# A scan and an expert layer in one kernel: blocks queued while rows are still dispatched, results gathered back by accumulating DMAs beside the block loop

**Trace summary.** How to read it: one execution, slowest core, us unless ns; L and a number is a source line. 1 busy time by engine, 2 the same in 40 slices (tenths; PEclk the granted TensorE clock), 3 DMA queues, 4 the chain that set the end, 5 groups by cost and what they waited for, 6 DMA issues and landing times.

```text
span 341.4 us, 6532 instructions
## 1 busy us (share of the span) xinstructions
PE 228.1 (67%) x1629; PEld 203.5 (60%) x1631; DVE 244.9 (72%) x887; ACT 207.2 (61%) x513; POOL 167.9 (49%) x176
## 2 busy tenths in 40 slices
PE   0343333564910817999999999999999999984000
PEld 0233333532400217999998999899999999983000
DVE  0655777756759503688998998889898999874364
ACT  0433333437799603778887888788887888873000
POOL 8327787777978710044444344444443444445200
PEclk9999999996985675999999999999999999997555
DMA  5911244441830145779886988598859987874399
GB/s 141 304 54 51 80 131 141 151 123 50 166 105 32 43 157 192 263 240 349 276 304 212 354 293 297 204 356 304 292 208 328 315 293 273 293 224 118 103 334 300
DMA packets 59969, 72.15 MB, mean 211 GB/s; under 512 B 12026, under 2 KB 46877, under 8 KB 59952
## 3 DMA queue, kind: packets, MB, share of 16 engines
q1 hardware_dynamic: 54624, 63.35, 56.8%
q0 software_dynamic: 4544, 8.57, 7.7%
q10 hardware_dynamic: 784, 0.05, 0.1%
HBM read 19.00 MB, written 12.79 MB: 93 GB/s over the span
## 4 chain that ended last, share of the span: by engine, by line
PE 47%; POOL 23%; issue 9%; DVE 7%; DMA 6%; ACT 3%; SPq 3%; ACTq 1%; DVEq 0%; POOLq 0%
POOL slot_rows L451 23%; PE bank L957 12%; PE bank L958 10%; PE bank L959 10%; PE bank L1002 7%; SPq L376 3%; PE bank L980 2%; PE bank L1004 2%; DMA xnT<-expert_rows 2%; DMA apar<-L_attn_a_param 2%; PE bank L1005 1%; ACT rows L576 1%; DMA expert_rows<-rows,idx 1%; PE bank L1010 1%; DVE zl L828 1%
## 5 line engine op out<-in xcount | busy, mean ns | idle before, releaser
L466 POOL DMA_INDIRECT expert_rows<-rows,idx x78 | 78.3, 1003 | 118.7 <-DVE rows L836 106.8
L451 POOL DMA_INDIRECT slot_rows<-rows,posu x64 | 79.7, 1245 | 28.6 <-issue 18.9
L957 PE MATMUL bank<-xh,w 128*128 128x256 f32 x156 | 48.9, 313 | 4.2 <-DVE xl L824 3.3
L957 PE MATMUL bank<-zh,wgs 128*128 128x256 f32 x156 | 47.4, 304 | 1.6 <-DVE zl L828 1.6
L576 ACT ACTIVATE rows<-bank,bst 128x256 f32<-128x256 f32 x78 | 32.8, 471 | 25.3 <-PE bank L959 25.3
L959 PE MATMUL bank<-xl,w 128*128 128x256 f32 x156 | 45.0, 289 | 0.0
L958 PE MATMUL bank<-xh,w 128*128 128x256 f32 x156 | 45.0, 289 | 0.0
L1002 PE MATMUL bank<-w3t,sh 128*128 x156 | 42.0, 335 | 4.0 <-DVE sl L841 2.1
L959 PE MATMUL bank<-zl,wgs 128*128 128x256 f32 x156 | 44.2, 283 | 0.0
L958 PE MATMUL bank<-zh,wgs 128*128 128x256 f32 x156 | 44.1, 283 | 0.0
L828 DVE TENSOR_TENSOR zl<-rows,zh 128x512 fp32r<-128x512 f32 x39 | 27.0, 693 | 18.9 <-ACT zh L581 18.9
(11 more groups left out here) (154 smaller groups left out, 575.0 us busy)
## 6 DMA issues: line engine op xcount, KB each, us to landing
w<-wt SPq DMA_DIRECT2D x39, 512.0 KB, 3.1
wgs<-wt SPq DMA_DIRECT2D x39, 512.0 KB
rows<-slot_rows SPq DMA_DIRECT2D x39, 133.0 KB
mult<-L_ffn_w SPq DMA_DIRECT2D x24, 128.0 KB, 3.7
rows<-L_attn_x SPq DMA_DIRECT2D x8, 256.0 KB, 6.6
mult<-L_ffn_wg SPq DMA_DIRECT2D x8, 256.0 KB, 3.7
gx<-expert_rows SPq DMA_DIRECT2D x4, 512.0 KB, 6.3
xnT<-expert_rows SPq DMA_DIRECT2D x4, 512.0 KB, 6.2
```

What stands on the lines that cost most here:

```text
L451: g.indirect_dma_start(out=slots_dram, in_=rows[:, c, :], in_offset=None, out_offset=bass.IndirectOffsetOnAxis(ap=posu[:, c, k:k + 1], axi ...
L466: g.indirect_dma_start(out=ys_dram, in_=y[:, at.slot(-3, RING), h, :], in_offset=None, out_offset=bass.IndirectOffsetOnAxis(ap=idx[:, at.s ...
L957: t.matmul(dst, w_hi, hi, start=start, stop=False)
```

**Starting point.**

| | us |
|---|---|
| three runs | 340.37, 343.66, 344.47 |
| the profiled execution, its own time | 343.52 |
| span of the profile | 341.4 |

**Computes.**

```python
# x: (4, 1024, 128); 8 experts, TOPK = 2, DFF = 256; all float32
xn = layernorm(x)
# recurrence over time, with block-diagonal gates
gate_x = sigmoid(block_diag(xn, ig_w) + ig_b); gate_a = sigmoid(block_diag(xn, ag_w) + ag_b)
log_a = -8 * gate_a * softplus(a_param); a = exp(log_a)
normed = xn * gate_x * sqrt(clip(1 - exp(2 * log_a), 1e-7))
p = clip(shifted(cumprod(a)), 1e-7)
h = p * cumsum(normed / p)
# experts
topv, topi = top_k(xn @ gate_w + gate_b, 2); probs = softmax(topv)
for e in range(8):
    we = sum(probs * (topi == e))
    z = (xn @ w1[e] + b1[e]) * (xn @ w2[e] + b2[e])
    ffn += we * (silu(z @ wg[e] + bg[e]) @ w3[e] + b3[e])
out = x + h + ffn
```

**Modification.** Which blocks exist is worked out three times, after 3, 5 and 8 routed chunks: blocks that are full by then are queued, the last time all that remain, in rounds over the experts (`enqueue`, with a matmul that spreads the table, and `table`). SyncE waits for a count (`s_ready`) that GpSimd raises when rows of queued blocks have landed, not for all rows. The scans and products `clips` and `inputs` of batches 1 to 3 move from ahead of the loop into it. Results of a block are stored by one plain DMA into the block's own place, and SyncE counts them. GpSimd, free of scattering, goes through the 8 chunks of tokens: for each it waits until the recurrence has passed and until the last block that holds one of its rows is stored (`until`), adds x by an accumulating DMA to the recurrence in SBUF, then gathers both results with accumulating indirect DMAs (4 for each of the two choices), and stores the chunk. The end phase on VectorE is gone. The recurrence runs in steps 7 to 38 of the loop, not 4 to 35.

The diff, cut to its core:

```diff
-FIRST = 4
+FIRST = 7
 LAST = FIRST + NC
+LOOPED = FIRST + NC - BODY
+
+UPDATES = (3, 5, CHUNKS)
+KNOWN = tuple(max(0, 4 * n - 7) for n in UPDATES[:-1]) + (NBLK,)
+NEWEST = (6, 4, 7)
+NEW = sum(NEWEST)
...
+        def rows_free(eng, first, end):
+
+            for n in range(first, end):
+                eng.wait_ge(s_disp[n], 16 * TOPK * CT)
+
+        def relay(pool, landed, u):
+
+            for n in range(landed, UPDATES[u]):
+                pool.wait_ge(s_disp[n], 16 * TOPK * CT)
+            if u == len(UPDATES) - 1:
+                pool.wait_ge(s_pads, 16 * (E + 1))
+            pool.wait_ge(s_table, 4 * (u + 1) + (u == len(UPDATES) - 1))
+            pool.sem_inc(s_ready, KNOWN[u] - (KNOWN[u - 1] if u else 0))
+            return UPDATES[u]
...
             sp.wait_ge(s_ball, 1)
+            sp.wait_ge(s_table, 4 * len(UPDATES) + 1)
             sp.wait_ge(s_wl, E)
-            regs = [sp.alloc_register(f"expert{n}") for n in range(BODY + 1)]
-            rows_at = [sp.alloc_register(f"base{n}") for n in range(BODY)]
-
-            def experts(first):
-                sp.reg_load(regs, eoff[0:1, bass.ds(first, BODY + 1)])
-                return [sp.snap(r, min_val=0, max_val=(E - 1) * BREC) for r in regs]
-
-            def bases(first):
-                sp.reg_load(rows_at, base_row[0:1, bass.ds(first, BODY)])
-                return [sp.snap(r, min_val=0, max_val=SLOTS) for r in rows_at]
-
-            def bring_rows(at, k, row):
+            experts = [sp.alloc_register(f"expert{n}") for n in range(2)]
...
+                sp.sem_inc(s_known, 1)
+                of_block = base_of(coming, base_row, at.plus(k), SLOTS)
+                if at.has(k - 4):
+                    sp.wait_ge(s_xl, at.plus(k - 3))
+                sp.dma_start(xg[:, i, :, :], rows_at(slots_dram, of_block)).then_inc(s_xg[i], 16)
+
+            def bring(at):
...
+                if at.has(-3):
+                    if at.static and at.plus(-3) == 0:
+                        sp.wait_ge(s_clear, 16)
+                    i = at.slot(-3, RING)
+                    to = base_of(going, base_y, at.plus(-3), (NBLK - 1) * BLK)
+                    sp.wait_ge(s_y, at.plus(-2))
+                    sp.dma_start(rows_at(ys_dram, to), y[:, i, :, :]).then_inc(s_yst[i], 16)
...
+                if at.has(-4):
+                    i = at.slot(-4, RING)
+                    sp.wait_ge(s_yst[i], at.quarter(-4) * 16 + 16)
+                    sp.sem_inc(s_stored, 1)
...
-            sp.wait_ge(s_attn, 2 * NC + 1)
-            sp.dma_start(decay[:, 0:TOK].rearrange("p (c h) -> p c h", h=P), xr).then_inc(s_xback, 16)
-
-            for i in range(RING):
-                sp.wait_ge(s_scat[i], 16 * HALVES * ((NBLK + RING - 1 - i) // RING))
-            yr = ys_dram.rearrange("(k c p) h -> p k c h", k=TOPK, p=P)
-            for g in range(YCHUNKS):
-                for k, buf in enumerate((gx, xnT)):
-                    sp.dma_start(buf[:, g * YT * P:(g + 1) * YT * P].rearrange("p (c h) -> p c h", h=P),
-                                 yr[:, k, g * YT:(g + 1) * YT, :]).then_inc(s_yin[g], 16)
-            orr = out.rearrange("b (c p) h -> p (b c) h", p=P)
-            for g in range(YCHUNKS):
-                sp.wait_ge(s_sum, g + 1)
-                sp.dma_start(orr[:, g * YT:(g + 1) * YT, :],
-                             mult[:, g * YT * P:(g + 1) * YT * P].rearrange("p (c h) -> p c h", h=P)).then_inc(s_out, 16)
-            sp.wait_ge(s_out, 16 * YCHUNKS)
+                bring_rows(At(0, j), 0)
+            steps(sp, bring, range(0, FIRST), range(LOOPED, NBLK + 4))
...
+            landed = 0
             for n in range(CHUNKS):
                 pool.wait_ge(s_route, n + 1)
                 for c in range(n * CT, (n + 1) * CT):
@@ -451,24 +487,46 @@
                         g.indirect_dma_start(out=slots_dram, in_=rows[:, c, :], in_offset=None,
                                              out_offset=bass.IndirectOffsetOnAxis(ap=posu[:, c, k:k + 1], axis=0))\
                             .then_inc(s_disp[n], 16)
-
-            scaled = pool.alloc_register("scaled")
-            pool.reg_mov(scaled, FIRST - 2)
-
-            def step(at):
-                if at.has(-3):
-                    if at.static:
-                        pool.wait_ge(s_y, at.plus(-2))
-                    else:
-                        pool.wait_ge(s_y, scaled)
-                        pool.reg_add(scaled, scaled, 1)
-                    for h in range(HALVES):
-                        g.indirect_dma_start(out=ys_dram, in_=y[:, at.slot(-3, RING), h, :], in_offset=None,
-                                             out_offset=bass.IndirectOffsetOnAxis(ap=idx[:, at.slot(-3, BODY), h:h + 1], axis=0),
-                                             bounds_check=YROWS - 1, oob_is_err=False)\
-                            .then_inc(s_scat[at.slot(-3, RING)], 16)
-
-            steps(pool, step, range(0, FIRST), range(LAST, NBLK + 3))
+                    if c == n * CT and n in UPDATES:
+                        landed = relay(pool, landed, UPDATES.index(n))
+            landed = relay(pool, landed, len(UPDATES) - 1)
+
+            xr = x.rearrange("b (c p) h -> p (b c) h", p=P)
+            orr = out.rearrange("b (c p) h -> p (b c) h", p=P)
+            acc = mult[:].rearrange("p (c h) -> p c h", h=P)
+            pool.wait_ge(s_posy, 1)
+            pool.wait_ge(s_until, 1)
+            done = [pool.value_load(until[0:1, n:n + 1], min_val=1, max_val=NBLK) for n in range(CHUNKS)]
+
+            def add_x(n):
+                pool.wait_ge(s_h, (n + 1) * CT + 1)
+                part = slice(n * CT, (n + 1) * CT)
+                g.dma_start(acc[:, part, :], xr[:, part, :], accum_op=ALU.add).then_inc(s_sumx[n], 16)
+
+            def add_rows(n, k, before, sem_of):
+                pool.wait_ge(before, 16 if k == 0 else 16 * CT)
+                for c in range(n * CT, (n + 1) * CT):
+                    g.indirect_dma_start(out=acc[:, c, :], out_offset=None, in_=ys_dram,
+                                         in_offset=bass.IndirectOffsetOnAxis(ap=posy[:, c, k:k + 1], axis=0),
+                                         compute_op=ALU.add).then_inc(sem_of, 16)
+
+            def give(n):
+                pool.wait_ge(s_sum1[n], 16 * CT)
+                part = slice(n * CT, (n + 1) * CT)
+                g.dma_start(orr[:, part, :], acc[:, part, :]).then_inc(s_out[n], 16)
+
+            for n in range(CHUNKS + 1):
+                if n < CHUNKS:
+                    add_x(n)
+                    pool.wait_ge(s_stored, done[n])
+                    pool.sem_inc(s_chunk, 1)
+                    add_rows(n, 0, s_sumx[n], s_sum0[n])
+                if n >= 1:
+                    give(n - 1)
+                if n < CHUNKS:
+                    add_rows(n, 1, s_sum0[n], s_sum1[n])
+            for n in range(CHUNKS):
+                pool.wait_ge(s_out[n], 16)
...
                     if at.has(-2):
                         eng.wait_ge(s_sl, at.plus(-1))
+                    if at.static and at.plus(-1) == 0:
+                        rows_free(eng, 3, 5)
                     eng.wait_ge(s_S2, at.plus(0))
                     for f in range(KF):
                         last = a.activation(act[:, f, :], p_s2[:, f * BLK:(f + 1) * BLK], ACT.Silu,
@@ -582,8 +644,10 @@
                 if at.has(-2):
                     eng.wait_ge(s_S3, at.plus(-1))
                     eng.wait_ge(s_wsel, at.plus(-1))
+                    if at.static and at.plus(-2) == 0:
+                        rows_free(eng, 5, 7)
                     if at.has(-6):
-                        eng.wait_ge(s_scat[at.slot(-6, RING)], at.quarter(-6) * (16 * HALVES) + 16 * HALVES)
+                        eng.wait_ge(s_yst[at.slot(-6, RING)], at.quarter(-6) * 16 + 16)
...
+            def enqueue(u):
+
+                if u == len(UPDATES) - 1:
+                    eng.wait_ge(s_ranked, CHUNKS)
+                    v.tensor_copy(pad_row[:], count[0:1, CHUNKS, :]).then_inc(s_padrow, 1)
...
+            def table(u):
+
+                now = slice(KNOWN[u - 1] if u else 0, KNOWN[u])
+                eng.wait_ge(s_spread, u + 1)
+                v.tensor_copy(of[:, now], p_spread[:, now]).then_inc(s_table, 1)
+                for t, width, at in ((eoff, BREC, 0), (eoff3, P, 0), (base_row, BLK, NBLK)):
+                    v.tensor_scalar(t[:, now], p_spread[0:1, at + now.start:at + now.stop], float(width), None, ALU.mult).then_inc(s_table, 1)
+                if u == len(UPDATES) - 1:
+                    v.tensor_scalar(base_y[:, 0:NBLK], p_spread[0:1, 2 * NBLK:3 * NBLK], float(BLK), None, ALU.mult).then_inc(s_table, 1)
...
+            def last_blocks():
+
+                rows_back()
+                own.mark(v.tensor_scalar(lastr[:], count[:, 1:, :], -1.0, None, ALU.add))
+                own.sync()
+                own.mark(v.tensor_scalar(lastr[:], lastr[:], BLK.bit_length() - 1, None, ALU.arith_shift_right))
```

(164 more changed lines are left out.)

201 lines of the change are left out of this document (96 added, 105 removed).

**Outcome.** The edit cost 24.0% of the run time.

The changed kernel takes 423.63 us (median of 4 runs, 422.76 to 426.17) against 344.07 us for the kernel before (4 runs, 340.37 to 344.8). The ratio is 1.240, with a 95% interval of 1.229 to 1.250: about 80 us slower. The spans of the two profiles differ by the same amount (421.2 and 341.4 us).

The account below looks back on a forecast made before the run. TensorE was taken to bound the loop, with the start and the last chunk's end around it. From 343.7 us, less 7 at the start, plus 4 in the loop, less 8 at the end: 333 us, 8 in 10 between 318 and 364.

Parts of the forecast that it names:

- The end, forecast 8 us shorter: After the loop: about 17 to 19 us in place of the old kernel's 26.5 us, a saving of about 8.
- the last chunk's 26 us: After the recurrence's step 38: last chunk adds x, gathers, lands and stores in 26 us, 9 of them before the loop ends.
- the other case: GpSimd's chunks run serially, eight of them 136 us, ending near 370 us, long after the loop; slower overall given 0.33.
- That rival's start: GpSimd's first chunk waits for about block 20, stored near 230 us, if an expert with few rows fills its block last.
- Its chunk: On GpSimd, eight indirect DMAs and three waits for landings make a chunk take some 17 us.
- priced as the old scatters: GpSimd's gathers cost what the old indirect DMAs did: 1.0 us each and a 0.3 us gap.
- Adding x was priced at 5 us: In the end phase, adding x to a chunk was estimated at 5 us.
- The loop, forecast 4 us longer: TensorE bounds the loop at about 4.5 us a block; VectorE work moved in comes in lumps and loses 4 us.
- SyncE's register loads in one sentence without a price: In the loop, SyncE's register loads in every step could add to the slower outcome; no size given.
- The term that the forecast did price: Three of four scans and products, 10.3 us of VectorE, move into the loop, where about 0.5 us a block is free.
- The start, forecast 7 us earlier: Ahead of the loop, early blocks start on early rows: up to 9.7 us won, about 7 us after added table work.
- the price of the table work: Ahead of the loop, added table work on VectorE before ScalarE's preparation costs about 3 us.

**Why the prediction was wrong.**

The change was forecast at 333 us, range 318 to 364, against 343.7 before, with faster the likeliest. It took 423.63 us, and 80 us more than before. The direction was wrong, and the time lay outside the range.

**The main cause.** The end is set by one serial chain on GpSimd. It goes through eight chunks of tokens; each adds x, gathers four times, waits, gathers four times, and stores. It began to gather at 231.1 us, when 14 blocks had been stored, and issued its last store at 413.3 us: 22.8 us a chunk, with 0.3 us of waiting for stored blocks after the first gather. With the second of the two gathers left out (one result of each token missing) the kernel took 387.5 us, 36.1 us less. With the loop repaired so far that its last result came 21.6 us earlier, at 342.0 us, the end of the span moved by 4.5 us, as the chain started 6.9 us earlier and was no shorter.

The slower loop has its share through the moment at which the chain can start. The 14th block's last result came at 223.1 us, in the kernel before at 203.2. An estimate from these two times: with the old loop's pace the chain starts and ends 20 us earlier, so about 20 of the 80 us are the loop's and 60 the chain's. No run had the new end with the old loop's pace.

**The end, forecast 8 us shorter, was 30.3 us longer.** The failing step is the structure of the sum: it took the end as the last chunk's 26 us, less 9 us that overlap the loop, as if the other seven chunks were done by then. The forecast worked out the other case too, a serial chain of eight chunks ending near 370 us, but as the rival, and with a third of the chance. Its numbers already spoke for it: eight times 17 us is 136 us, which ends by 333 us, the store of 5.6 us included, only if the chain starts before about 190 us. That rival's start, about 230 us, was met by chance (block 14 at a slower pace, not block 20). Its chunk was too small: 17 us against 22.8. The gathers were priced as the old scatters, 1.0 us and a 0.3 us gap; an adding gather takes 1.6 us. With gathers that only copy, each took 1.02 us, a chunk that did not wait for the loop 17.5 to 20.1 us, and the kernel 390.3 us. Adding x was priced at 5 us and took 5.3 to 7.5 us until the next gather could go.

The Trainium skill, in "DMA: Bandwidth & Descriptors", section "Rules for kernel authors", has an accumulating DMA issued from GpSimd, and tells to wait for the earlier DMA's semaphore before another access of the same bytes. By that rule the three additions to a chunk must not overlap, and the kernel waits accordingly: the trace has 31.0 us of waits for x and 14.6 us for the first gathers. No run left these waits out. But the rule holds for the same bytes, and each chunk has its own: x could be added to the next chunk while the present one is gathered, which the order of GpSimd's program prevents and no run tried.

**The loop, forecast 4 us longer, was 47.9 us longer.** The forecast looked at TensorE and VectorE, and named SyncE's register loads in one sentence without a price. That was the missing term, and it stands in two places: in SyncE's queue, and in the register load on TensorE. In each step SyncE now issues five DMAs and not four (2.3 us), makes three register loads (1.9 us by their medians) and passes more waits and counts; from one weight transfer to the next it takes 5.8 us, and waited only 4.6 us for VectorE in 210 us. Weights came 3.6 us ahead of their use in such a step, not 7.1. TensorE's step went from 4.55 to 5.84 us. With two register loads a step put into the kernel before, SyncE took 4.5 to 4.7 us, about the loop's pace, TensorE did not wait for it, and the kernel took 348.0 us: the queue was full, but not over. With the loads made once for eight steps in the changed kernel the last result came only 7.8 us earlier; with the stores of results moved one step back as well, 19.5 us earlier. The loads in every step were therefore not the whole of it. The order mattered too: SyncE had waited 37.1 us for results of VectorE with the next weights behind that wait. And loads made once for eight steps are not free: a set of 25 registers takes 5 to 6 us, more than SyncE's lead hid. With the stores late and the scans back ahead of the loop, two steps after such a set still took 7.4 and 7.0 us.

The term that the forecast did price, scans and products moved beside the loop, was seen: with the loads batched and the stores late, the three steps with a moved scan took 6.5 to 6.8 us, and with the scans ahead of the loop 4.2 to 4.6 us. With the scans ahead, and TensorE loading 8 registers at a time, the loop was 5.0 us shorter from its first product to its last result, about the 4 us of the forecast, though it began 2.9 us later and so ended only 2.1 us earlier.

The register load on TensorE grew as well, from 1.96 us for 8 registers to 3.3 us for 10 (medians), and TensorE's wait after it, at every eighth step, from 0.3 to 0.4 us to as much as 3.2 us. The number of registers is not the whole reason: in the kernel before with register loads put into SyncE's every step it still had 8 registers and took 3.16 us, and the 4.6 us which that kernel lost stand there. Why it takes longer beside SyncE's loads stays open. From 150 to 360 us TensorE waited 7.3 us behind this load, 13.8 us for biases that SyncE brings and 14.6 us ahead of the blocks' second products, for something that the profile does not name. How the 47.9 us divide exactly over the causes was not measured: no run had the old loop's time with the new stores, and the best of them still ended it at 342.0 us, 27.9 us after the old one.

**The start, forecast 7 us earlier, was 1.5 us later.** The mechanism was right, early blocks no longer wait for the last dispatch, and ScalarE's 9.75 us of idle time are gone. But the price of the table work was put at 3 us and was 11.5 us. The forecast counted it as work on VectorE alone; but a matmul that spreads each of the three tables stands in TensorE's order. The first two waited 7.5 and 7.4 us for VectorE with the next chunk's transposes behind them, and the last matmul of the routing started 10.2 us later than before (80.63 against 70.40 us). The third waited 6.9 us ahead of the gates, which ScalarE waits for. ScalarE began them at 90.96 us, where it had begun at 79.31, and its preparation ended at 127.8 us, where it had ended at 116.3. This rests on the two traces; no run moved those matmuls.

**What to carry to other kernels.**

When work is moved onto an idle engine beside a loop, sum the whole of its serial chain, every item with its waits for landings, and lay it from the moment its first input exists: if the start plus the sum is later than the loop's end, the chain is the kernel, and the last item's cost says nothing. Count a queue engine's step like a compute engine's, register loads and waits included; when it fills the step, the next instruction added to it slows the loop. And a wait placed in a queue ahead of transfers that others need takes away part of the lead that hides everything else: moving it one step back brought the loop's end 11.7 us forward.

**What the runs showed of the hardware.**

An indirect DMA that adds took 1.63 us on GpSimd in the mean, one that copies 1.02 us, over 64 each.

A register load from SBUF on SyncE took 0.27 us at the least for one register and 0.77 us in the median for two. In one set 9 registers took 2.67 us and twice 8 registers 1.67 and 1.66 us; in another run the last of these loads, read from one place later in its table, took 0.53 us. On TensorE 10 registers took 3.3 us in the median. A load of 8 registers on TensorE took 1.96 us in the kernel before, and 3.16 us when SyncE made two register loads in every step and nothing else differed (medians of 6). The Trainium skill, in "DMA: Bandwidth & Descriptors", section "Latency and other measured facts", gives such a load a floor of about 600 ns; here the fastest loads of a single register took 270 ns, and the measurement decides.

After two waits of 2.55 and 2.06 us in one step of the changed kernel and 1.5 us of products at full clock, TensorE ran at about half pace for 3.7 us: by the granted clock 0.54 of 2.4 GHz, so nearly all at 1.2 GHz, and then full again. So here a wait in the loop cost more than its length. The windows (start:end, us, busy us of PE, PEld, DVE, ACT, POOL; granted clock, DMA share, GB/s):

```profile
215.48:219.20 3.72, 3.72 (x18) 3.72 (x19) 1.93 (x6) 2.21 (x8) 0.00 (x0) 0.54 0.62 227
219.20:222.00 2.80, 2.80 (x27) 2.80 (x26) 1.73 (x8) 1.79 (x6) 0.00 (x0) 1.00 0.62 216
```
